# A graph layer and a gated value layer on eight cores: x and the adjacency as whole stretches, the adjacency in a ring of its own

## The edit

In memory the pieces of x and of the adjacency now follow each other, each piece laid out by partition in itself, so that a load reads one stretch of memory. The bytes, the tiles in SBUF and the number of loads are the same. The two loads of the adjacency are issued by ScalarE, in its own ring, ahead of everything else that ScalarE does; SyncE issues the pieces of x behind each other.

```diff
+        def piece(source, a, b):
+
+            return source[a * P:b * P].rearrange("(p t) d -> p t d", p=P)
...
             def load_x(i):
                 a, b = X_CUTS[i], X_CUTS[i + 1]
-                sp.dma_start(x_mine[:] if i == 0 else xn[:, a:b], x[:, a:b]).then_inc(x_in[i], 16)
-
-            def load_adj(i):
-                a, b = ADJ_CUTS[i], ADJ_CUTS[i + 1]
-                sp.dma_start(adj_sb[:, a:b], adj_T[:, a:b]).then_inc(adj_in[i], 16)
+                sp.dma_start(x_mine[:] if i == 0 else xn[:, a:b], piece(x, a, b)).then_inc(x_in[i], 16)
 
             load_x(0)
             sp.dma_start(nb_parts[:], W_nb_parts).then_inc(nb_parts_in, 16)
             sp.dma_start(b_comb_row, b_comb).then_inc(b_comb_in, 16)
-            load_x(1)
-            load_adj(0)
-            load_x(2)
-            load_adj(1)
-            load_x(3)
+            for i in range(1, len(X_CUTS) - 1):
+                load_x(i)
             sp.dma_start(self_parts[:], W_self_parts).then_inc(self_parts_in, 16)
...
+            for i in range(len(ADJ_CUTS) - 1):
+                a, b = ADJ_CUTS[i], ADJ_CUTS[i + 1]
+                act.dma_start(adj_sb[:, a:b], piece(adj_T, a, b)).then_inc(adj_in[i], 16)
             act.wait_ge(eps_made, 1)
             nc.scalar.activation(table[:, 0:1], eps[:], ACT.Sqrt)
...
+    def in_pieces(a, cuts):
+
+        parts = [a[i * P:j * P].reshape(j - i, P, -1).transpose(1, 0, 2).reshape((j - i) * P, -1)
+                 for i, j in zip(cuts, cuts[1:])]
+        return laid(np.concatenate(parts))
...
-        in_maps.append({"x": laid(x_c.reshape(tiles, P, D).transpose(1, 0, 2)),
-                        "adj_T": laid(adj_c.reshape(tiles, P, window).transpose(1, 0, 2)), **shared})
+        in_maps.append({"x": in_pieces(x_c, X_CUTS), "adj_T": in_pieces(adj_c, ADJ_CUTS), **shared})
```

More of the change, by code:

```diff
@@ L54, in gnn_ffn @@
 def gnn_ffn(nc, x, adj_T, W_nb_parts, W_self_parts, b_comb, gate_parts, out_parts, V, attn_rows, out):
-    TILES, D = x.shape[1:]
-    R = adj_T.shape[2]
+    TILES, D, R = x.shape[0] // P, x.shape[1], adj_T.shape[1]
     K = D // P
```

## What the kernel has to compute

```python
def gnn(x, adj, W_self, b_self, W_nb, b_nb, W_comb, b_comb):
    mask = (adj > 0).astype(x.dtype)
    deg = jnp.sum(mask, axis=1, keepdims=True)
    agg = mask @ x / jnp.maximum(deg, 1.0)
    combined = jnp.concatenate([x @ W_self + b_self, agg @ W_nb + b_nb], axis=-1)
    return jax.nn.relu(combined @ W_comb + b_comb)

def ffn(x, positions, scales, value_weight, out_W, out_b):     # 128 positions
    distances = jnp.linalg.norm(x[:, :, None, :] - positions[None, None, :, :], axis=-1)
    attn = jax.nn.softmax(scales / (distances + 0.1), axis=-1)
    return jnp.einsum('btn,btd,nde->bte', attn, x, value_weight) @ out_W.T + out_b

x = x + gnn(layernorm(x), adj, ...)          # x: 1354 x 256, adj: 1354 x 1354
x = x + ffn(layernorm(x)[None], ...)[0]      # value_weight: 128 x 256 x 256
```

## Where the time went without the edit

| | |
|---|---|
| time, median of 3 runs | 187.86 us (186.79 to 187.89) |
| profiled execution, its own time | 187.9 us |
| its span, slowest core (core 6) | 186.0 us (all cores 183.3 to 186.0) |
| granted TensorE clock, core by core | 0.966 to 1.000 |
| busy, share of the span | PE 93%, POOL 85%, DVE 70%, ACT 64% |
| moved by DMA | 47.32 MB, mean 254 GB/s |

### One profiled run, no edit

The page is one execution under the profiler, slowest core; times in us unless marked ns, Lnnn a source line. Parts: engine busy times, 40 slices in busy tenths (PEclk is TensorE's granted clock), DMA queues, the critical chain, the costliest instruction groups (busy, mean ns, idle before and its releaser), DMA issues.

```text
span 186.0 us, 3201 instructions; the slowest of 8 cores (183.3 to 186.0 us)
## 1 busy us (share of the span) xinstructions
PE 173.8 (93%) x1220; PEld 168.5 (91%) x1220; DVE 130.3 (70%) x250; ACT 118.3 (64%) x165; POOL 157.5 (85%) x65
## 2 busy tenths in 40 slices
PE   7649997799999999999999999999999999999990
PEld 7449765699999999999999999999999999999990
DVE  1558777756767999886868787786868687784021
ACT  3245646467577986877878686868777785934000
POOL 2444699668999999999999999999999999999700
PEclk9978999859999999999999999999999999999999
DMA  6999999999999999997998889699988976000001
GB/s 165 247 303 348 328 343 349 339 351 221 336 274 306 315 299 229 329 332 294 291 363 226 280 284 337 249 327 370 225 290 317 339 274 243 12 4 0 0 0 37
DMA packets 10656, 47.32 MB, mean 254 GB/s; under 512 B 1169, under 2 KB 1682, under 8 KB 10642
## 3 DMA queue, kind: packets, MB, share of 16 engines
q1 hardware_dynamic: 7906, 37.64, 59.5%
q10 hardware_dynamic: 2736, 9.49, 18.8%
HBM read 46.87 MB, written 0.26 MB: 253 GB/s over the span
## 4 chain that ended last, share of the span: by engine, by line
PE 83%; DVE 6%; DMA 5%; SPq 1%; issue 1%; ACT 1%; DVEq 0%
PE ps L849 53%; PE ps L851 22%; DMA v_raw<-x 5%; PE ps L840 3%; DVE mask_sum L577 1%; DVE stats L543 1%; PE ps L812 1%; DVE ps L637 1%; PE ps L807 1%; PE ps L831 1%; PE ps L796 1%; PE ps L754 1%; SPq L294 0%; PE ps L826 0%; DVE mv L546 0%
## 5 line engine op out<-in xcount | busy, mean ns | idle before, releaser
L392 POOL TENSOR_TENSOR v_low<-v_raw,v_hi 128x1536 fp32r<-128x1536 f32 (+1 forms) x43 | 147.8, 3496 | 7.3 <-ACT v_hi L406 6.9
L849 PE MATMUL ps<-u_parts,v_hi 128*128 128x340 f32 x512 | 139.3, 355 | 0.1
L851 PE MATMUL ps<-u_parts,v_low 128*128 128x170 f32 x512 | 123.8, 242 | 0.0
L851 PEld LDWEIGHTS ps<-u_parts,v_low 128*128 128x128 f32 x512 | 99.0, 193 | 0.0
L849 PEld LDWEIGHTS ps<-u_parts,v_hi 128*128 128x128 f32 x512 | 97.2, 190 | 0.5 <-issue 0.3
L709 DVE TENSOR_TENSOR u_parts<-ps,u_parts 128x510 fp32r<-128x510 f32 x84 | 53.9, 684 | 23.6 <-ACT u_parts L433 22.9
L433 ACT ACTIVATE u_parts<-ps 128x510 fp32r<-128x510 f32 x84 | 46.1, 595 | 32.7 <-PE ps L851 25.1
L406 ACT ACTIVATE v_hi<-v_raw 128x1536 fp32r<-128x1536 f32 (+1 forms) x42 | 61.9, 1477 | 2.0 <-DMA v_raw<-V 1.9
L700 DVE TENSOR_TENSOR ps<-attn_bc,ps 128x510 f32<-128x510 f32 x72 | 46.1, 686 | 0.0
L700 DVE TENSOR_TENSOR ps<-ps,zT 128x510 f32<-128x510 f32 x12 | 7.8, 692 | 7.1 <-PE ps L840 7.1
L754 PE MATMUL ps<-v_raw 128*128 128x170 f32 x44 | 8.5, 356 | 3.2 <-DVE v_raw L558 3.2
(11 more groups left out here) (97 smaller groups left out, 71.3 us busy)
## 6 DMA issues: line engine op xcount, KB each, us to landing
v_raw<-V SPq DMA_DIRECT2D x42, 768.0 KB, 21.7
attn_bc<-attn_rows ACTq DMA_DIRECT2D x18, 510.0 KB, 10.6
v_raw<-x SPq DMA_DIRECT2D x3, 384.0 KB, 9.5
v_raw<-W_nb_parts SPq DMA_DIRECT2D x1, 513.0 KB, 4.7
v_raw<-W_self_parts SPq DMA_DIRECT2D x1, 513.0 KB, 11.3
v_raw<-V SPq DMA_DIRECT2D x1, 512.0 KB, 10.8
v_raw<-adj_T SPq DMA_DIRECT2D x1, 510.0 KB, 10.3
v_raw<-adj_T SPq DMA_DIRECT2D x1, 425.0 KB, 8.5
```

What stands on the lines that cost most here:

```text
L392: nc.gpsimd.tensor_tensor(v_lo[:, slot_of(g), 0:n].rearrange("p n k e -> p n (k e)"), v_raw[:, slot_of(g), 0:n], v_hi[:, g % HIGH_SLOTS, 0 ...
L849: nc.tensor.matmul(o_bank[e][:, 0:2 * R], v_hi[:, high, i, k, cols], parts.rearrange("p a r -> p (a r)"), start=begins, stop=False)
L851: return nc.tensor.matmul(o_bank[e][:, R:2 * R], v_lo[:, low, i, k, cols], parts[:, 0], start=False, stop=ends)
```

## Measured

The kernel now needs 1.3% more time.

The kernel takes 190.37 us (median of 4 runs, 189.71 to 190.75) where the kernel before takes 187.53 us (median of 4, 186.79 to 187.89): a ratio of 1.0132, 95% interval 1.0103 to 1.0161 (the medians themselves lie 2.84 us or 1.5% apart). In the traced execution (189.71 us, slowest span 187.4 us, core 3) the start of the last stage has moved, and the stage itself has not.

| start of | before | after |
|---|---|---|
| moments of the first piece of x | 3.98 | 5.61 |
| bias sum, the first work on the neighbour weights | 6.42 | 10.23 |
| moments of the second piece of x | 8.36 | 11.96 |
| sum of the mask | 17.02 | 18.99 |
| first product of the last stage | 35.78 | 37.64 |

The account below looks back on a forecast made before the run. TensorE runs almost without a gap from about 36 us, so only that stage's start could move: second piece of x 2.0 us later, less 1.9 us of waits, nothing to speak of. Forecast 188.0 us, 186.4 to 189.8.

Parts of the forecast that it names:

- only the start of the last stage can move: TensorE from about 36 us to the end: it runs almost without a gap, so the change moves only that stage's start.
- 1.9 us at most are to win behind the second piece of x: VectorE's waits for the adjacency's first half, 1.32 us, and x's third piece, 0.57, close: 1.9 us at most.
- the second piece comes 3.6 us later at the rates of before: Loads of x: 2,511 KB needed, moved at about 11.8 us; 3.6 us later, less 1.9, 1.7 us lost.
- whole stretches would bring rate: Early loads: at 340 GB/s from about 1.5 us, the second piece lands near 9.1 us and 1.0 us is won.
- the likeliest case: Second piece of x: near 10.2 us, 2.0 later, less 1.9 us of waits, nothing to speak of.
- the forecast's slow end of 190 us: No rate gained, rings share evenly, second piece holds VectorE until 12 us or later, idle TensorE loses clock: 190 us.
- the second ring costs by itself: ScalarE's ring, rival in the later-issue run: it costs whenever used, 189.5 us or more though the second piece is early.

## Review

### Why the prediction was wrong

The main cause of the slower time, a ratio of 1.0132, is the order in which bytes arrive. The adjacency, in a ring of its own (the queue of the loads that one engine issues) from the first moment, takes half of what the DMA engines move while the first loads run (0.59 MB beside 0.59 MB between 1 and 6 us on the slowest core, 50 to 55% on all eight). The second piece of x, with 935 KB more ahead of it or beside it, is worked on at 11.96 instead of 8.36 us (mean of eight cores), and the last stage starts 1.86 us later. With the ring alone and the old layout it started 2.1 us later; with the layout alone it started 0.2 us earlier; and with one ring and the adjacency ahead of the weights and the rest of x it started 2.6 us later.

- **That only the start of the last stage can move.** This held in the traces. From the first product to the end the cores took 149.0 us before and 148.6 after.
- **That 1.9 us at most are to win behind the second piece of x.** This held. The 1.9 us were VectorE's waits on the slowest core for the first half of the adjacency and the third piece of x; in the mean of the eight cores these add up to 1.5 us. After the change VectorE waits for no load behind the second piece. That piece stands 3.60 us later and the sum of the mask only 1.97 us later: 1.6 us came back in the mean.
- **That the second piece comes 3.6 us later at the rates of before.** This case of the sum gave what the chip did: 3.60 us, and 1.86 us lost at the last stage where it gave 1.7. That it fits so closely is in part luck: the sum had 2,511 KB by 11.8 us, and on the chip 2,660 KB had moved by 11.96 (mean of the eight cores). More bytes than the sum had came ahead, at a somewhat higher rate, and the two nearly cancel. The forecast had this case as the bad end, not as the likeliest.
- **That whole stretches would bring rate.** This is the step that failed. The forecast read the higher rate of the later stretches of the profile before, 326 to 376 GB/s against 244 to 287, as a matter of the layout, and put the likeliest case about halfway: the second piece near 10.2 us, nothing won or lost. With the new layout and the old order the cores moved 269 GB/s from 2 to 12.4 us, 257 before, and the second piece came at 8.13 us, 0.23 us earlier (at 8.26 us when this was run again). The term was worth 1.6 us (11.8 to 10.2) in the sum and 0.1 to 0.2 us on the chip; with the adjacency in its own ring, too, the second piece came at 12.14 us with the old layout and 11.96 with the new. Two stretches that differ in what is loaded differ in when it is loaded too; what holds the rate down in the first 12 us was not found, but it is not the gaps between the rows of x and of the adjacency.
- **The size at the end.** The medians lie 2.84 us apart, 1.0 us more than the later start; the ratio gives 2.5 us. The two traced executions lie 1.81 us apart (187.9 and 189.71 us), as the start has it; the rest is in no trace. The other three runs after took 190.2 to 190.8 us, with slowest spans of 188.0 to 188.1 us where the traced one had 187.4. The time stood 1.9 us above the slowest span in the traced run before, and 2.1 to 2.7 us above it in the four runs after; the kernel before showed 1.75 to 3.1 us on the other chips. The interval of the ratio begins at 1.9 us, so the start may be nearly all of it; that was not settled. A loss of TensorE's clock, which the forecast's slow end of 190 us had besides, is not seen in the last stage, which is no longer than before.

Two rivals fell. That the second ring costs by itself: one ring with the adjacency ahead gave starts as late (second piece of x at 12.59 us, last stage at 38.41, against 12.14 and 37.90 with the second ring and the same layout) and 1.76 us more, against 1.78. That the late neighbour weights alone are the cause: they do hold TensorE's fold, the product of these weights with those that combine them (it starts at 10.33 us on the slowest core, at 6.04 on the slowest before, and takes 3.68 us in the mean of the eight cores, 3.02 before). On the slowest core after the change TensorE needs the mask's sum no earlier than VectorE has it; but VectorE, done with the weights at 11.1 us there, still waits 1.03 us for x, and on five cores TensorE waits for VectorE. By these times early weights alone would win 0.3 us at most on the slowest core (the mask's sum is ready at 21.90 us, TensorE at 22.21); that was not tried.

The Trainium skill, "DMA: Bandwidth & Descriptors", section "Issuing engines are not separate DMA queues", says that loads issued by different engines run on the same 16 DMA engines and interleave, and that issuing on several engines saves only issue time. The equal 0.59 MB of the two rings agree with it, and so does the rate with the ring alone: 243 GB/s from 1 to 12 us, 234 before. What the second ring changed here is the order, and the order is what this change paid for.

### What to carry to other kernels

A second ring for early loads is a decision on order: count, for the load that the first long chain of work waits for, the bytes ahead of it before and after, with those that the other ring moves meanwhile (here all of its 935 KB, at about half of the rate). Taking waits away further down the chain is worth at most what they add up to, and a delay of the load that starts the chain is paid first. A rate read off another stretch of the profile is no term of a sum until a run has changed the one thing it is put down to.

### What the runs showed that was not expected

A ring that started late did not get its half at once. With ScalarE's two loads issued at 5.4 us, behind the loads that SyncE had already issued, its ring moved 0.11 MB from 6.4 to 11 us beside SyncE's 1.19 MB on the slowest core (0.07 to 0.12 beside 1.19 to 1.26 on all eight), and then 0.68 beside 0.78 MB; the first half of the adjacency, 425 KB, took 10.3 us from issue to landing, where it had taken 5.0 us when issued at 0.75 us. The Trainium skill, "DMA: Bandwidth & Descriptors", section "Queues, rings and completion order", has each DMA engine take turns between the rings that it has work for, a packet at a time. Had the late ring had work on every engine from its issue on, the two would by that rule have moved alike; they did not, and the measurement decides. What held the late ring back is not shown.
